# Delta-rule heads: pair levels inside 32 tokens by column tiles, joins 16 and 32 on 32x32 tiles, one product per level

**Profiler page.** The page is one execution under the profiler, slowest core; times in us unless marked ns, Lnnn a source line. Parts: engine busy times, 40 slices in busy tenths (PEclk is TensorE's granted clock), DMA queues, the critical chain, the costliest instruction groups (busy, mean ns, idle before and its releaser), DMA issues.

```text
span 2554.9 us, 24004 instructions
## 1 busy us (share of the span) xinstructions
PE 1785.7 (70%) x8160; PEld 1190.3 (47%) x8160; DVE 1691.5 (66%) x2410; ACT 846.9 (33%) x941; POOL 415.6 (16%) x363
## 2 busy tenths in 40 slices
PE   3515656613399994467788887888877878767498
PEld 0101111213155552245666666666655766657347
DVE  6589999485111112368798888988888888874511
ACT  2322222112033330143454433444334544332330
POOL 0000000001600006222222222222222212221000
PEclk9858777856699997678899998999999999988797
DMA  6403333001255552101101111111111011111000
GB/s 228 134 17 115 115 114 115 35 0 57 103 158 174 178 156 87 49 23 44 37 28 39 43 39 46 24 43 38 34 46 40 28 38 34 39 31 32 3 0 17
DMA packets 167244, 164.91 MB, mean 65 GB/s; under 512 B 57560, under 2 KB 139032, under 8 KB 165616
## 3 DMA queue, kind: packets, MB, share of 16 engines
q1 hardware_dynamic: 162544, 151.28, 19.6%
q0 software_dynamic: 4608, 12.59, 1.5%
HBM read 119.47 MB, written 44.37 MB: 64 GB/s over the span
## 4 chain that ended last, share of the span: by engine, by line
PE 39%; DVE 23%; issue 7%; DMA 6%; POOL 4%; ACT 2%; SPq 0%; DVEq 0%; POOLq 0%; ACTq 0%
PE ps L524 5%; PE ps L743 5%; PE ps L765 5%; PE ps L611 4%; DVE arena L1587 4%; DMA arena<-diag_scratch 3%; DVE arena L1582 3%; PE ps L779 3%; PE ps L574 2%; DVE y_acc L1623 2%; PE ps L918 2%; PE ps L778 2%; PE ps L573 2%; DVE y_acc L1619 2%; POOL arena L1721 2%
## 5 line engine op out<-in xcount | busy, mean ns | idle before, releaser
L1747 POOL TENSOR_TENSOR arena<-arena 128x256 f32<-128x256 f32 x224 | 220.3, 987 | 908.0 <-PE ps L743 907.7
L743 PE MATMUL ps<-arena 128*128 128x128 f32 x1792 | 258.0, 291 | 54.8 <-DVE arena L1587 37.5
L471 PE MATMUL ps<-arena,ident 128*128 128x512 f32 x256 | 176.4, 827 | 170.5 <-DVE arena L1327 170.5
L743 PEld LDWEIGHTS ps<-arena 128*128 128x128 f32 x1792 | 237.5, 204 | 90.2 <-issue 65.2
L1582 DVE TENSOR_TENSOR arena<-arena 128x512 f32<-128x512 f32 x224 | 199.9, 892 | 48.0 <-PE ps L743 32.8
L1587 DVE COPY_PREDICATED arena<-pmask,ps 128x512 f32<-128x512 int32 x224 | 196.5, 877 | 0.0
L765 PE MATMUL ps<-arena 128*128 128x128 f32 x768 | 122.0, 325 | 104.1 <-DMA arena<-diag_scratch 103.9
L1452 DVE TENSOR_TENSOR arena<-arena,ps 48x384 f32<-48x384 f32 x32 | 17.8, 556 | 265.1 <-PE ps L524 265.1
L471 PEld LDWEIGHTS ps<-arena,ident 128*128 128x128 f32 x256 | 54.9, 237 | 292.7 <-DVE arena L1327 186.6
L611 PE MATMUL ps<-x_T,arena 128*128 128x512 f32 x384 | 176.9, 604 | 15.9 <-ACT arena L1133 11.6
L765 PEld LDWEIGHTS ps<-arena 128*128 128x128 f32 x768 | 114.6, 236 | 117.0 <-DMA arena<-diag_scratch 85.8
(11 more groups left out here) (263 smaller groups left out, 3471.6 us busy)
## 6 DMA issues: line engine op xcount, KB each, us to landing
arena<-bc_scratch SPq DMA_DIRECT2D x64, 512.0 KB, 4.5
arena<-diag_scratch SPq DMA_DIRECT2D x32, 512.0 KB, 4.9
arena<-in_w_gu SPq DMA_DIRECT2D x34, 368.0 KB, 3.2
xe_scratch<-arena SPq DMA_DIRECT2D x12, 1024.0 KB, 5.3
arena<-xe_scratch SPq DMA_DIRECT2D x32, 384.0 KB, 4.0
ye_scratch<-arena SPq DMA_DIRECT2D x32, 384.0 KB, 2.9
diag_scratch<-arena SPq DMA_DIRECT2D x18, 512.0 KB, 3.2
arena<-in_w_d SPq DMA_DIRECT2D x34, 256.0 KB, 3.3
```

The lines of the kernel that those rows point to most:

```text
L471: mm = pe.matmul(ps[:, 4 * (1 - l) + 2 * e + hf, :], ident[:], mb_yc[:, e, hf * HALF:(hf + 1) * HALF], start=(n == 0), stop=(n == DS - 1))
L743: mm = pe.matmul(ps[:, 4 + g, (c % 4) * C:(c % 4 + 1) * C], k_khat[:, c * C:(c + 1) * C], up, start=True, stop=True)
L1747: pool.tensor_tensor(v, v, hi, ALU.mult).then_inc(s["fk_ev"], 1)
```

**Timings so far.**

| | before |
|---|---|
| median of 3 runs | 2558.37 us (2556.76 to 2558.47) |
| the profiled execution | 2556.73 us |
| its span | 2554.9 us |
| granted clock, mean over the span | 0.86 |
| PE busy | 1785.7 us (70%) |
| DVE busy | 1691.5 us (66%) |
| ACT busy | 846.9 us (33%) |
| POOL busy | 415.6 us (16%) |
| instructions | 24004 |

**Task.**

```python
B, T, HID = (2, 256, 256)
H, DK, DV = (16, 128, 128)
KC = 4
EPS = 1e-06
```

**Change tried.** The diff is cut to its core. Five levels (pairs inside 32 tokens) now compute, for each chunk, four products of 32 columns each, whose results stand below one another on the partitions (`k_ntc`, 32 wide in place of 128); two levels keep the whole product and copy out blocks without a mask. Each level is one product of all 8 chunks in place of two halves. The joins work on blocks of 32 and 64 in place of whole chunks under a mask. ScalarE places the compact scores into the wide tile, and computes the last tap of each convolution in place of VectorE's first. The base inverse of head h+1 runs at the end of step h instead of the beginning of step h+1, and works on the transposed block. Loops over pairs of heads are written out.

```diff
+BLK = 32
+NR = C // BLK
+IN_BLK = 5
...
+        def in_blocks(e):
+
+            v = nb_dram.rearrange("c p k -> (c p k)").rearrange("(n x) -> n x", x=BLK * BLK)
+            return v[:, e * BASE * BLK:(e + 1) * BASE * BLK].rearrange("n (j k) -> n j k", k=BLK)[
+                :, :, e * BASE:(e + 1) * BASE]
 
...
 
             def blocks_out(h, slot):
 
-                sp.wait_ge(s["p_ev"], h * 14 + 14)
-                sp.dma_start(square(2), k_nt2[slot][:, :, 0, :]).then_inc(s["nb_out"], 16)
+                sp.wait_ge(s["p_ev"], h * 7 + IN_BLK)
+                sp.dma_start(nb_dram.rearrange("c p k -> p c k"), k_ntc[slot][:, :, 0, :]).then_inc(s["nb_out"], 16)
                 sp.wait_ge(s["nb_out"], h * 16 + 16)
-                sp.dma_start(bl_nt[0:NBLK], on_diagonal(2)).then_inc(s["nb_in"], 16)
+                for e in range(2):
+                    sp.dma_start(bl_nt[e * 32:(e + 1) * 32], in_blocks(e)).then_inc(s["nb_in"], 16)
 
             def blocks_back(h):
 
-                for q, src in enumerate((bl_x, bl_xt)):
+                for q, src in enumerate((bl_xt, bl_x)):
                     sp.wait_ge(s["bl_done"], h * 2 + q + 1)
-                    sp.dma_start(on_diagonal(q), src[0:NBLK]).then_inc(s["xb_out"], 16)
-                wait(sp, "y_mm", h * 2 * len(JOINS))
+                    for e in range(2):
+                        sp.dma_start(on_diagonal(q, e), src[e * 32:(e + 1) * 32]).then_inc(s["xb_out"], 16)
+                wait(sp, "y_mm", h * 3)
                 wait(sp, "d1_mm", h)
-                sp.wait_ge(s["xb_out"], h * 32 + 32)
-                sp.dma_start(k_x, square(0)).then_inc(s["xu_in"], 16)
-                sp.dma_start(k_up, square(1)).then_inc(s["xu_in"], 16)
+                sp.wait_ge(s["xb_out"], h * 64 + 64)
+                sp.dma_start(k_up, square(0)).then_inc(s["xu_in"], 16)
+                sp.dma_start(k_x, square(1)).then_inc(s["xu_in"], 16)
 
...
@@ -718,71 +722,115 @@
                     post_out(h - 1, 1, 6)
                 yield
 
-            def self_products(h, g):
+            def self_products(h):
 
                 pe.wait_ge(s["b_khat"], h + 1)
-                if g == 0:
-                    wait(pe, "kt_sb", h)
-                for c in range(4 * g, 4 * g + 4):
-                    mm = pe.matmul(ps[:, 4 + g, (c % 4) * C:(c % 4 + 1) * C], k_khat[:, c * C:(c + 1) * C],
-                                   k_qhat[:, c * C:(c + 1) * C], start=True, stop=True)
+                wait(pe, "p_ev", h * 7)
+                for c in range(NCH):
+                    for r in range(NR):
+                        at = slice(c * C + r * BLK, c * C + (r + 1) * BLK)
+                        mm = pe.matmul(ps[r * BLK:(r + 1) * BLK, 5, c * BLK:(c + 1) * BLK], k_khat[:, at],
+                                       k_qhat[:, at], start=True, stop=True)
                 mm.then_inc(s["p0_mm"], 1)
 
-            def pair_products(h, slot, n, g):
-
+            def pair_products(h, slot, n):
+
+                bs = LEVELS[n]
                 if n == 0:
                     pe.wait_ge(s["b_kq"], h + 1)
-                    pe.wait_ge(s["p0_ev"], h * 2 + (g + 1))
+                    wait(pe, "kt_sb", h)
                 else:
-                    pe.wait_ge(s["fq_ev"], h * 14 + (2 * (n - 1) + g + 1))
-                    pe.wait_ge(s["fk_ev"], h * 14 + (2 * (n - 1) + g + 1))
-                    pe.wait_ge(s["p_ev"], h * 14 + (2 * (n - 1) + g + 1))
-                for c in range(4 * g, 4 * g + 4):
-                    up = k_kq2[slot][:, :, c * C:(c + 1) * C].rearrange(
-                        "p q (n two s) -> p q n two s", two=2, s=LEVELS[n])[:, :, :, 1, :]
-                    mm = pe.matmul(ps[:, 4 + g, (c % 4) * C:(c % 4 + 1) * C],
-                                   k_khat[:, c * C:(c + 1) * C], up, start=True, stop=True)
+                    pe.wait_ge(s["fq_ev"], h * 7 + n)
+                    pe.wait_ge(s["fk_ev"], h * 7 + n)
+                    pe.wait_ge(s["p_ev"], h * 7 + n)
+                for c in range(NCH):
+                    if n < IN_BLK:
+                        for r in range(NR):
+                            at = slice(c * C + r * BLK, c * C + (r + 1) * BLK)
+                            up = k_kq2[slot][:, :, at].rearrange("p q (n two s) -> p q n two s", two=2, s=bs)[:, :, :, 1, :]
+                            mm = pe.matmul(ps[r * BLK:(r + 1) * BLK, 4 + n % 2, c * BLK:(c + 1) * BLK], k_khat[:, at],
+                                           up, start=True, stop=True)
+                    else:
+                        at = slice(c * C, (c + 1) * C)
+                        up = k_kq2[slot][:, :, at].rearrange("p q (n two s) -> p q n two s", two=2, s=bs)[:, :, :, 1, :]
+                        mm = pe.matmul(ps[:, 4 + c // 4, (c % 4) * C:(c % 4 + 1) * C], k_khat[:, at], up,
+                                       start=True, stop=True)
                 mm.then_inc(s["p_mm"], 1)
 
...
-                        pe.wait_ge(s["z_ev"], h * (2 * len(JOINS)) + (2 * (n - 1) + g + 1))
-                    for c in range(4 * g, 4 * g + 4):
-                        mm = pe.matmul(ps[:, g, (c % 4) * C:(c % 4 + 1) * C], k_nt2[slot][:, c, 0, :], k_x[:, c, :],
+            def join16_y(h, slot):
+
+                wait(pe, "o_ev", h * 2)
+                pe.wait_ge(s["xu_in"], h * 32 + 32)
+                for c in range(NCH):
+                    for r in range(NR):
+                        b = slice(r * BLK, (r + 1) * BLK)
+                        mm = pe.matmul(ps[b, r, c * BASE:(c + 1) * BASE], k_ntc[slot][b, c, 0, :],
+                                       k_x[b, c, r * BLK:r * BLK + BASE], start=True, stop=True)
+                mm.then_inc(s["y_mm"], 1)
+
+            def join16_z(h):
+                pe.wait_ge(s["y_ev"], h * 3 + 1)
+                for c in range(NCH):
+                    for r in range(NR):
+                        b, at = slice(r * BLK, (r + 1) * BLK), c * BASE
+                        pe.matmul(ps[b, r, P + at:P + at + BASE], k_up[b, c, b], k_y[b, c, 0:BASE],
+                                  start=True, stop=True)
+                    for r in range(NR):
+                        b, at = slice(r * BLK, (r + 1) * BLK), c * BASE
+                        mm = pe.matmul(ps[b, r, 2 * P + at:2 * P + at + BASE], k_y[b, c, 0:BLK],
+                                       k_up[b, c, r * BLK + BASE:(r + 1) * BLK], start=True, stop=True)
+                mm.then_inc(s["z_mm"], 1)
+
+            def join32_y(h, slot):
+
+                pe.wait_ge(s["z_ev"], h * 3 + 1)
+                for c in range(NCH):
+                    for a in range(2):
+                        lo, up = slice(64 * a, 64 * a + 32), slice(64 * a + 32, 64 * a + 64)
+                        mm = pe.matmul(ps[up, a, c * 32:(c + 1) * 32], k_nt2[slot][lo, c, 0, up], k_x[lo, c, lo],
                                        start=True, stop=True)
-                    mm.then_inc(s["y_mm"], 1)
-
-            def inverse_z(h, n):
-                bs = JOINS[n]
-                for g in range(2):
-                    pe.wait_ge(s["y_ev"], h * (2 * len(JOINS)) + (2 * n + g + 1))
-                    for c in range(4 * g, 4 * g + 4):
-                        at = (c % 4) * C // 2
-                        low = k_y[:, c, :].rearrange("p (n two s) -> p n two s", two=2, s=bs)[:, :, 0, :]
-                        upp = k_up[:, c, :].rearrange("p (n two s) -> p n two s", two=2, s=bs)[:, :, 1, :]
-                        if n < len(JOINS) - 1:
-                            pe.matmul(ps[:, 2 + g, at:at + C // 2], k_up[:, c, :], low, start=True, stop=True)
-                        mm = pe.matmul(ps[:, 2 + g, 256 + at:256 + at + C // 2], k_y[:, c, :], upp,
+                mm.then_inc(s["y_mm"], 1)
+
+            def join32_z(h):
+
+                pe.wait_ge(s["y_ev"], h * 3 + 2)
+                for c in range(NCH):
+                    for a in range(2):
+                        lo, up = slice(64 * a, 64 * a + 32), slice(64 * a + 32, 64 * a + 64)
+                        pe.matmul(ps[up, 2 + a, c * 32:(c + 1) * 32], k_up[up, c, up], k_y[up, c, lo],
+                                  start=True, stop=True)
+                        mm = pe.matmul(ps[lo, 2 + a, c * 32:(c + 1) * 32], k_y[up, c, lo], k_up[up, c, up],
                                        start=True, stop=True)
-                    mm.then_inc(s["z_mm"], 1)
+                mm.then_inc(s["z_mm"], 1)
+
+            def join64_y(h, slot):
+
+                pe.wait_ge(s["z_ev"], h * 3 + 2)
+                for c in range(NCH):
+                    mm = pe.matmul(ps[64:P, 0, c * 64:(c + 1) * 64], k_nt2[slot][0:64, c, 0, 64:C],
+                                   k_x[0:64, c, 0:64], start=True, stop=True)
+                mm.then_inc(s["y_mm"], 1)
+
+            def join64_z(h):
+
+                pe.wait_ge(s["y_ev"], h * 3 + 3)
+                for c in range(NCH):
```

(256 more changed lines are left out.)

136 lines of the change are left out of this document (56 added, 80 removed).

**Predicted.** Neither PE nor VectorE alone was the bound; both wait on each other. PE at about 60 us plus 6 to 8 of waits gives 67 us a head, 8 less, over 15 heads 120 off 2558.4: 2440 us, range 2320 to 2575.

**Outcome.** Slower: a run takes 2.3% more time than it did.

The changed kernel took 2614.43 us (median of 4 runs, 2613.51 to 2624.66), the kernel before 2558.42 us on the same chip. The ratio is 1.0229, with a 95% interval of 1.0203 to 1.0255: 56 us slower, where 118 us faster had been forecast.

A forecast was written before the change was run, and what follows sets the result against it.

The forecast's parts named there:

- PE's wait of 6.5 us a head for the diagonal blocks mostly goes, as they are inverted a step earlier: First join: PE waits 103.9 us in all, 6.5 a head, on diagonal blocks; the earlier base inverse removes most of it.
- VectorE is relieved of 13 us a head: VectorE's 63 us a head: copies 7 us less, 32-wide joins 2.5, convolution tap 2.2, self copy and merged halves 1.5.
- The 2.2 us a head that it counted for the convolution tap given to ScalarE: First convolution tap, moved from VectorE to ScalarE at 740 ns each: 2.2 of the 13 us a head saved.
- A record of a small product costs 40 to 60 ns, so PE gains little: PE's pair, self and join records: about 41 us a head before, 35 to 48 us after, so little or no gain.
- the total of 736: A head's pair, self and join records on PE grow from 256 to about 736; a pair level from 16 to 128.
- A head takes about 75 us: Period of a head before the change, taken from the pair products' 16 heads lying in about 1,205 us.
- PE at about 60 us with 6 to 8 us of waits gives 67 us a head: Whole head after the change: PE's busy time plus waits gives 67 us, 8 less, over 15 heads 120 us off.
- Against it stands the loss of the two interleaved halves of a level: Pair levels: each becomes one chain of product, decay, copy; named as a counterweight, with no size given.
- The strongest rival named ahead of the run: 480 extra records a head cost 70 ns or more; PE bounds at 80 us a head, about 2640 us; slower 0.19.

**Why the prediction was wrong.**

**The main cause of the outcome** is an order on SyncE's queue that the change left as it was, while it moved the work ahead of it. The base inverse of a head now ends in the step before, but its results are stored behind a load of beta that waits until GpSimd has scaled the values, in the step after. In the trace the blocks were ready at 1654.4 us and stored from 1672.1. With the store put ahead of that load, and nothing else changed, the kernel took 2532.4 us in place of 2614.4; the kernel before took 2558.9 beside it. The 82 us that this order costs are more than the whole loss of 56. They are about half of the miss: 2614 us were measured for a forecast of 2440, and 92 us of the difference stay with the store put first.

Point by point:

- *PE's wait of 6.5 us a head for the diagonal blocks mostly goes, as they are inverted a step earlier.* This is the step that failed, and it turned the sign. PE still waited 72.0 us in all there (103.9 before), and VectorE, whose next instruction in order needs the join, 164.0 us against 87.3. With the store put first PE's wait was 2.5 us, as forecast, and VectorE's 93.2. The prediction looked at which engine computes the blocks earlier and not at the queue that carries them. The diff showed it: the load of beta stands ahead of the blocks' way back, and waits for an instruction of the step after.
- *VectorE is relieved of 13 us a head.* Right in kind, somewhat too large. In 1300 to 2200 us it is busy 766.35 us before and 602.38 after: by the periods of 78.4 and 84.4 us, 66.8 and 56.5 us a head, 10.3 less. The copies under a mask take 551 ns for 256 elements where two took 877 each. The 2.2 us a head that it counted for the convolution tap given to ScalarE were worth nothing: with the tap back on VectorE, and the store first, the kernel took 2525.6 us against 2532.4.
- *A record of a small product costs 40 to 60 ns, so PE gains little.* Mis-sized: 5,120 of them take 75.1 us, 14.7 ns each. A narrow level has 64 records a head (5,120 over 16 heads and five levels) and not the 128 named, though the total of 736 is right; 736 at 40 to 60 ns would be 29 to 44 us, where 35 to 48 were put down. The rows of the pair, self and join products add up to 649.8 us before, 40.6 a head, and to 288.4 after, 18.0 a head (time in which two rows run at once is counted in both). Yet PE's busy time fell by only 8 us a head, from 63.9 to 55.9. The rest went to matmuls that the change left alone, for which the forecast had no term: the projections went from 604 to 684 ns a record, the gated outputs' products from 397 to 472, at a granted clock of 0.84 for 0.95. The result for PE was near the forecast's 60 by two errors that offset each other, which is luck.
- *A head takes about 75 us.* It took 78.4, by the distance of the same instruction ten heads apart. The forecast divided the stretch of all products by 16, though the first steps are shorter (57.6 and 70.8 us).
- *PE at about 60 us with 6 to 8 us of waits gives 67 us a head.* This failed too: a head took 84.4 us, and 78.5 with the blocks stored first, which is why even the mended order gives 26 us and not 118. With the blocks stored first PE is busy 54.4 us of a head's 78.5 and VectorE 56.2. Each waits over 22 us, where in the kernel before PE's idle time was 14.5 us and VectorE's 11.6. The forecast took the 6.5 us of the blocks off an idle time that had been 14.5, and let every other wait stay as it was.
- *Against it stands the loss of the two interleaved halves of a level.* This pointed the right way and was given no price. VectorE's wait at the decays, for the products of the levels, grew from 48.0 us in all to 151.4, and was 140.6 with the store put first: 5.8 us a head more than before, over half of the 10.6 us that VectorE's idle time had grown.

Where those waits lie is read from the traces; what would take them away is only partly shown. The interleaved halves were not put back in the changed kernel. The order of work counts: with the store first, moving one subtraction of VectorE ahead of the base inverse gave 23 us more, and in the kernel before, putting the two halves of a level together, with the same instructions, cost 40 us. Two candidates proved small: returning the convolution tap to VectorE changed 2532.4 us to 2525.6, within the uncertainty, and raising the granted clock from 0.85 to 0.91 with unread matmuls left it at 2535.9. Without the store put first, such matmuls raised the clock from 0.84 to 0.91 and took 2614.4 us to 2599.3, at most a small part of the loss as far as these two pairs tell; no run raised the clock without adding work. In the chain of waits with the blocks first, the stretch ahead of the second join is a run of projections on PE (L615), each released by a copy on ScalarE (L1189, L1151, L1153):

```profile
34 pieces in order of time: start us, us, what
...
1636.15 1.03 ACT arena L1189
...
1637.23 5.29 PE ps L615 x8
...
1642.59 1.12 ACT arena L1151
1643.70 0.92 ACT arena L1153
...
1644.67 3.71 PE ps L615 x8
...
1649.42 1.03 ACT arena L1153
...
1650.49 3.70 PE ps L615 x8
```

The projections share two PSUM banks with all other side work, so a projection, its copies and the next projection are serial. That this chain is what holds the 78.5 us is read from the trace and wasn't tried.

The strongest rival named ahead of the run, small records of 70 ns or more that make PE the bound at 80 us a head, came near in time (2640 us) by luck: the records cost 14.7 ns, a fifth, and PE was busy 55.9 us of a head's 84.4. The Trainium skill's page "TensorEngine Tiling (Array Packing)", section "Tiling Modes", says that different tiles can load weights and multiply in parallel. The trace agrees: 64 records on 32x32 tiles took 0.72 us together, though a single one takes 178 ns.

**What to carry to other kernels.**

When a change makes a result ready earlier, follow it through the queue that carries it: a transfer is issued no sooner than the waits of everything ahead of it on that queue, whatever buffer they guard. Where two engines are each over 80% busy and hand work to one another, time taken off both can come back as waits until the hand-offs are re-placed as well; a forecast should take the idle time that the trace shows, here 14.5 us a head, and need a reason for each microsecond that it removes. Price a stream of small matmuls by the length of the whole stream, not by one record's duration or its weight load's.

**What the runs showed of the hardware.**

- 64 records of 128x32 weights and 32 columns on four column tiles take 0.75 us in all, 11.7 ns a record, at a granted clock of 1.00 (from 1683.73 us), though one alone lasts about 0.2 us; their weight loads, 0.67 us in all, run beside them. At a granted clock of 0.50 the like stream took 1.08 us (from 1705.27 us). The Trainium skill's page named above, section "Instruction Overhead", gives about 60 cycles for each matmul on Trainium2. At 2.4 GHz 11.7 ns are 28 cycles for a record and 56 for a float32 matmul of two records: counted by the matmul the trace agrees, counted by the record it lies below, and the measurement decides.
- A decay of VectorE on 128x1024 elements took 1.23 us where nothing held it, and 2.51 us from 1670.24 us on, while GpSimd's multiplication (L1836) ran from 1669.31 to 1671.67 us: it ended 1.1 us after GpSimd's, as if it had run only then. In the kernel before, a 128x512 decay of 0.69 us took 2.85 us beside a GpSimd addition of 3.34 us. The one that began first kept its time: at 1666.77 us VectorE's decay began 0.05 us ahead of a GpSimd multiplication on 128x512 and took 1.23 us, GpSimd's 2.53; at 1697.09 us GpSimd's began first and took 1.11 us, and VectorE's decay 2.09. The Trainium skill's page "SBUF — State Buffer", section "Who interferes with whom", says that a VectorE instruction with two inputs in SBUF contends with a GpSimd instruction that reads SBUF; these rows agree.
- PE's granted clock in the heads followed how full PE was: 0.95 at 733.83 us of 900 busy, 0.91 at 690.05, 0.84 at 595.93. Less work on PE made the work that was left slower, here 684 ns for 604. Which matmuls pay depends on where the waits lie, and the mean clock alone does not tell it: the projections took 650 ns at 0.91 with the unread matmuls, and 620 ns at 0.85 with the blocks stored first.
